# A residual add one slot later, row scales on one engine, and two normalisations moved

## The edit

GpSimd adds tile u-1 to its rows of x in slot u, between the two products of tile u, instead of tile u at the end of slot u. VectorE alone makes the row scales: a reciprocal of the maxima, then a multiplication by 127; ScalarE's division of the maxima falls away, and the factor 1/127 goes into the column scales. VectorE's row sums stand ahead of the product that leaves PSUM. Rows 8 and 9 are normalised at the end of ScalarE's slot -1, no longer at the end of its fill and inside the slot.

```diff
 # ScalarE, slot
+                first = isinstance(u, int) and u == -1
-                if live(u, 10):
+                if live(u, 10) and not first:
                     normalise(u, r)
...
+                for v, q in split_tiles(u, r) if first else []:
+                    normalise(v, q)
                 for v, q in split_tiles(u, r):
                     split_upper(v, q)
-                if live(u, 6):
-                    row_scales(u, r)
 # ScalarE, fill
-                act.copy(rscale[:, :], F_ps[:, :]).then_inc(rscale_ready, 1)
+                act.activation(rscale[:, :], F_ps[:, :], ACT.Copy, scale=1.0 / INT8_MAX).then_inc(rscale_ready, 1)
                 upper_wvo(3)
-                normalise(*of(8, 10))
 # VectorE
             def row_inverses(u, r):
...
+                    wait(dve, amax_done, u + 7)
+                    dve.reciprocal(arec[:, gs, ja - 1:ja + 1], amax[:, ga, ja - 1:ja + 1]).then_inc(arec_done, 1)
+            def row_steps(u, r):
...
+                    wait(dve, arec_done, pairs(u, r, 6) + 1)
+                    dve.tensor_tensor(linv[:, gs, ja - 1:ja + 1], arec[:, gs, ja - 1:ja + 1], steps_127[:, ja - 1:ja + 1],
+                                      ALU.mult).then_inc(linv_done, 1)
             def slot(u, r):
+                if live(u, 12):
+                    row_sums(u, r)
                 if live(u, 0) and not ending(u):
                     product_back(u, r)
...
-                if live(u, 12):
-                    row_sums(u, r)
+                if live(u, 12):
+                    wait(dve, bn_part, u + 13)
                 if live(u, 5):
                     scan(u, r)
                 if live(u, 12):
-                    wait(dve, bn_part, u + 13)
+                    row_moments(u, r)
                 if live(u, 5):
                     mix_r_in(u, r)
                     mix_v_in(u, r)
-                if live(u, 12):
-                    row_moments(u, r)
...
                     lower_half_v(u, r)
+                if live(u, 6):
+                    row_inverses(u, r)
                 if live(u, 1) and not closing(u):
                     gate_v(u, r)
                 if live(u, 6):
-                    row_inverses(u, r)
+                    row_steps(u, r)
 # GpSimd
+            def add_rows(u, r):
+                wait(pool, prod_done, u + 1)
+                pool.tensor_tensor(x_sb[:, r % RING, :], x_sb[:, r % RING, :], sf[:, r % 2, :], ALU.add).then_inc(out_done, 1)
             def slot(u, r):
+                factors = live(u, 12) and (r + 12) % 2 == 1
                 if live(u, 0) and not ending(u):
                     wait(pool, sf_done, u + 1)
                     pool.tensor_tensor(sf[:, r % 2, :], sf[:, r % 2, :], f1[:, r % 2, :], ALU.mult).then_inc(silu_done, 1)
+                if not isinstance(u, int) or u > 0:
+                    add_rows(u - 1, r - 1)
                 if live(u, 0) and not ending(u):
                     wait(pool, p2_done, u + 1)
                     wait(pool, silu_done, u + 1)
                     pool.tensor_tensor(sf[:, r % 2, :], sf[:, r % 2, :], p2[:, r % 2, :], ALU.mult).then_inc(prod_done, 1)
+                if factors:
+                    row_variances(u, r)
                 if live(u, 5):
                     lower_r(u, r)
-                if live(u, 12) and (r + 12) % 2 == 1:
-                    row_variances(u, r)
+                if factors:
+                    row_roots(u, r)
                 for v, q in split_tiles(u, r):
+                    if isinstance(u, int) and u < 0:
+                        pool.wait_ge(xn_done, v + 11)
                     split_lower(v, q)
-                if live(u, 12) and (r + 12) % 2 == 1:
-                    row_roots(u, r)
-                if live(u, 0) and not ending(u):
-                    wait(pool, prod_done, u + 1)
-                    pool.tensor_tensor(x_sb[:, r % RING, :], x_sb[:, r % RING, :], sf[:, r % 2, :], ALU.add).then_inc(out_done, 1)
-                if live(u, 12) and (r + 12) % 2 == 1:
+                if factors:
                     row_shifts(u, r)
```

More of the change, by code:

```diff
@@ L80, in mixer_kernel @@
         amax = sb("amax", [P, 2, GT])
-        lscale = sb("lscale", [P, GS, GT])
+        arec = sb("arec", [P, GS, GT])
         linv = sb("linv", [P, GS, GT])
@@ L107, in mixer_kernel @@
         eps = sb("eps", [P, GT])
+        steps_127 = sb("steps_127", [P, GT])
         zero = sb("zero", [P, 1])
@@ L173, in mixer_kernel @@
         rstd_step, rstd_done = sem("rstd_step"), sem("rstd_done")
-        xn_done, amax_done, lscale_done, linv_done = sem("xn_done"), sem("amax_done"), sem("lscale_done"), sem("linv_done")
+        xn_done, amax_done, arec_done, linv_done = sem("xn_done"), sem("amax_done"), sem("arec_done"), sem("linv_done")
         y_done, q_done = sem("y_done"), sem("q_done")
@@ L549, in scale_rows @@
                 act.activation(y[:, r % 2, :], xn[:, (g % 2) * GT + j, 0:H], ACT.Copy, scale=linv[:, g, j:j + 1]).then_inc(y_done, 1)
[L551 to L556, removed]
             def rhs_magnitudes():
@@ L609, in fill @@
                 normalise(*of(3, 10))
-                row_scales(*of(1, 6))
                 act.wait_ge(mix_ready, 1)
@@ L636, in fill @@
                 mix_x_v(*of(2, 5))
-                row_scales(*of(3, 6))
                 act.wait_ge(inverse_spread, 1)
@@ L674, in _ @@
             dve.memset(eps[:, :], EPS)
+            dve.memset(steps_127[:, :], INT8_MAX)
             dve.memset(xn[:, :, H:H + 1], 1e-12)
@@ L779, in row_inverses @@
             def row_inverses(u, r):
+                ja, ga, gs = (r + 6) % GT, ((r + 6) // GT) % 2, ((r + 6) // GT) % GS
+                if ja % 2 == 1:
+                    wait(dve, amax_done, u + 7)
+                    dve.reciprocal(arec[:, gs, ja - 1:ja + 1], amax[:, ga, ja - 1:ja + 1]).then_inc(arec_done, 1)
+            def row_steps(u, r):
                 ja, gs = (r + 6) % GT, ((r + 6) // GT) % GS
                 if ja % 2 == 1:
-                    wait(dve, lscale_done, pairs(u, r, 6) + 1)
-                    dve.reciprocal(linv[:, gs, ja - 1:ja + 1], lscale[:, gs, ja - 1:ja + 1]).then_inc(linv_done, 1)
+                    wait(dve, arec_done, pairs(u, r, 6) + 1)
+                    dve.tensor_tensor(linv[:, gs, ja - 1:ja + 1], arec[:, gs, ja - 1:ja + 1], steps_127[:, ja - 1:ja + 1],
+                                      ALU.mult).then_inc(linv_done, 1)
             def product_back(u, r):
@@ L791, in product_back @@
                 F_bank = XT_ps[0] if ending(u) else F_ps
-                dve.scalar_tensor_tensor(out=f1[:, r % 2, :], in0=F_bank[:, :], scalar=lscale[:, (r // GT) % GS, r % GT:r % GT + 1],
+                dve.scalar_tensor_tensor(out=f1[:, r % 2, :], in0=F_bank[:, :], scalar=amax[:, (r // GT) % 2, r % GT:r % GT + 1],
                                          in1=rscale[:, :], op0=ALU.mult, op1=ALU.mult).then_inc(f1_done, 1)
@@ L889, in fill @@
                 row_inverses(*of(1, 6))
+                row_steps(*of(1, 6))
                 fold_maxima(1)
@@ L905, in fill @@
                 row_inverses(*of(3, 6))
+                row_steps(*of(3, 6))
                 mix_r_in(*of(3, 5))
```

## What the kernel has to compute

```python
xn = layernorm(x)
# recurrent branch: state runs along the sequence
new_state = xn_t + state * d                 # d = exp(-exp(time_decay))
v_in = xn * time_mix_v + prev * (1 - time_mix_v)
r_in = xn * time_mix_r + prev * (1 - time_mix_r)
s = sigmoid(r_in @ Wr.T) * ((v_in @ Wv.T) @ Wo.T)
# int8 branch
lhs_scale = max(amax(|xn|, row), 1e-12) / 127
rhs_scale = max(amax(|rhs|, column), 1e-12) / 127
q = round(xn / lhs_scale) @ round(rhs / rhs_scale)
g = silu(q * lhs_scale * rhs_scale)
out = x + s * g
```

## The kernel as it stood

| what | value |
|---|---|
| time, median of 3 runs | 833.96 us (832.63 to 835.18) |
| profiled execution: its own time, its span | 833.85 us, 831.8 us |
| busy share: TensorE, VectorE, ScalarE, GpSimd | 97%, 94%, 94%, 91% |
| busy in 600 to 700 us: TensorE, VectorE, ScalarE, GpSimd | 99.9, 97.5, 98.5, 96.8 us |
| first matmul of R of two tiles in a row | 401.77 and 407.81 us |
| ScalarE's sigmoid of R, 98 tiles apart | 100.41 and 698.74 us |
| end of the fill on ScalarE: idle, waiting for GpSimd's row factors | 3.23 us |
| ScalarE's mix waits for the turned halves | 7.4 us in 17 waits, the longest 1.4 |
| chain that ended last: GpSimd, DMA, issue, TensorE | 54%, 15%, 14%, 10% |

### Profiler output for the unedited kernel

The page is one execution under the profiler, slowest core; times in us unless marked ns, Lnnn a source line. Parts: engine busy times, 40 slices in busy tenths (PEclk is TensorE's granted clock), DMA queues, the critical chain, the costliest instruction groups (busy, mean ns, idle before and its releaser), DMA issues.

```text
span 831.8 us, 14504 instructions
## 1 busy us (share of the span) xinstructions
PE 808.6 (97%) x3709; PEld 366.2 (44%) x3709; DVE 779.2 (94%) x1258; ACT 779.0 (94%) x1360; POOL 760.6 (91%) x900
## 2 busy tenths in 40 slices
PE   3999999999999999999999999999999999999998
PEld 3544444444444444444444444444444444444444
DVE  7989999999999999999999999999999999999973
ACT  6989999999999999999999999999999999999862
POOL 2669999999999999999999999999999999999885
PEclk9999999999999999999999999999999999999999
DMA  9247877877777777767777777777777777776421
GB/s 323 70 116 187 177 198 191 188 194 194 196 189 194 196 189 195 197 184 198 200 194 190 189 202 186 199 197 192 191 191 201 188 196 194 188 191 159 127 72 56
DMA packets 252802, 151.34 MB, mean 182 GB/s; under 512 B 202460, under 2 KB 202728, under 8 KB 252776
## 3 DMA queue, kind: packets, MB, share of 16 engines
q1 hardware_dynamic: 252752, 151.05, 68.5%
q10 hardware_dynamic: 24, 0.01, 0.0%
HBM read 37.75 MB, written 65.01 MB: 124 GB/s over the span
## 4 chain that ended last, share of the span: by engine, by line
POOL 54%; DMA 15%; issue 14%; PE 10%; ACT 5%; SPq 1%; DVE 1%; POOLq 1%; ACTq 0%; DVEq 0%
POOL gate L981 14%; POOL gate L985 12%; POOL r_lo L935 11%; DMA xT<-split_rows 8%; DMA split_rows<-halves 6%; POOL x_sb L996 6%; POOL halves L975 4%; POOL rstd L957 4%; ACT gate L573 1%; PE R_ps L427 1%; PE R_ps L429 1%; PE R_ps L428 1%; PE VO_ps L429 1%; PE F_ps L441 1%; PE VO_ps L428 1%
## 5 line engine op out<-in xcount | busy, mean ns | idle before, releaser
L427 PE MATMUL R_ps<-wr_hi,r_hi 128*128 128x512 f16 x512 | 194.0, 379 | 5.4 <-ACT gate L577 2.4
L429 PE MATMUL R_ps<-wr_hi,r_lo 128*128 128x512 f16 x512 | 194.0, 379 | 0.0
L428 PE MATMUL R_ps<-wr_lo,r_hi 128*128 128x512 f16 x512 | 194.0, 379 | 0.0
L427 PE MATMUL VO_ps<-wvo_hi,v_hi 128*128 128x512 f16 x512 | 193.6, 378 | 0.3 <-DVE gate L816 0.2
L428 PE MATMUL VO_ps<-wvo_lo,v_hi 128*128 128x512 f16 x512 | 193.6, 378 | 0.0
L429 PE MATMUL VO_ps<-wvo_hi,v_lo 128*128 128x512 f16 x512 | 193.6, 378 | 0.0
L985 POOL TENSOR_TENSOR gate<-gate 128x512 f32<-128x512 f32 x127 | 162.0, 1276 | 18.2
L981 POOL TENSOR_TENSOR gate<-gate 128x512 f32<-128x512 f32 x127 | 161.9, 1275 | 16.9 <-ACT gate L573 15.9
L996 POOL TENSOR_TENSOR x_sb<-x_sb,gate 128x512 f32<-128x512 f32 x127 | 162.0, 1275 | 0.3
L736 DVE TENSOR_TENSOR_SCAN state<-XT,state,xT 128x512 f32<-128x512 f32 x120 | 153.4, 1279 | 6.1 <-ACT W L521 5.6
L935 POOL TENSOR_TENSOR r_lo<-r,r_hi 128x512 f16<-128x512 f32 x128 | 148.7, 1161 | 9.8 <-ACT r_hi L526 9.8
(11 more groups left out here) (130 smaller groups left out, 1241.3 us busy)
## 6 DMA issues: line engine op xcount, KB each, us to landing
x_sb<-in_L_attn_x_dram SPq DMA_DIRECT2D x128, 256.0 KB, 2.8
out_dram<-x_sb SPq DMA_DIRECT2D x127, 256.0 KB, 2.5
split_rows<-halves SPq DMA_DIRECT2D x120, 256.0 KB, 2.2
yT<-y SPq DMA_TRANSPOSE x128, 2.4
xT<-split_rows SPq DMA_TRANSPOSE x120, 3.3
gate<-in_L_attn_Wo_dram SPq DMA_DIRECT2D x1, 1024.0 KB, 8.1
state<-in_L_attn_Wv_dram SPq DMA_DIRECT2D x1, 1024.0 KB, 10.6
gate<-in_L_attn_Wr_dram SPq DMA_DIRECT2D x1, 1024.0 KB, 12.7
```

What stands on the lines that cost most here:

```text
L427: pe.matmul(bank[:, out], hi[:, g, c, cols], w_hi[:, c, out], start=(c == 0), stop=False)
L428: pe.matmul(bank[:, out], hi[:, g, c, cols], w_lo[:, c, out], start=False, stop=False)
L429: last = pe.matmul(bank[:, out], lo[:, g, c, cols], w_hi[:, c, out], start=False, stop=(c == HC - 1))
```

## Forecast, written ahead of the run

GpSimd's row and the split halves' way through DRAM alternate as limit; a group takes 8.5 + 18.2 = 26.7 us instead of 24.4, over 29 groups +66 us, less 3 of fill: 897 us, 8 in 10 between 858 and 912.

## Measured

The kernel now needs 14.2% more time.

The changed kernel takes 951.82 us (median; 950.85 to 953.24) where the kernel before, timed beside it, takes 833.30 us: a ratio of 1.1422, 95% interval 1.1394 to 1.145, 118.5 us more. Of the page after, these lines answer to the table of before: busy time, the chain that ended last, and the three groups with the new waits (the last field is the idle time just before them and what ended it).

What follows compares the result with a forecast made beforehand.

Steps and rivals of the forecast that it cites:

- The late transposes: SyncE, once in four tiles: store waiting for the add delays transposes to about 3.95 us; next sigmoid 8.5 us, not 6.19.
- The other three slots of a group: Slots of a four-tile group without the late transposes: 18.2 us together, added to 8.5 for 26.7 us a group.
- this loop through ScalarE: VectorE's row sums between the gate product and the product the sigmoid waits for: estimated at 6.1 to 6.3 us.
- The fill: Before the steady tiles: some 3 us of ScalarE's idle time at its end goes, taking 3 us off the total.
- The rival: Transposes' lateness absorbed, only GpSimd's shorter chain counts: about 110 tiles gain 0.065 us each, fill 3: 824 us; faster given 0.08.
- the small waits: On GpSimd: 0.5 us from sigmoid's end to next product, and products 1.42 us apart for 1.28 us of work; the change takes them.

## Afterwards

### Why the prediction was wrong in size and right in direction

The work goes through the engines in slots, one tile each, and four slots make a group. The main cause of the slowdown, 833.3 to 951.8 us, is where the residual add was put. With the add of a tile back at the end of GpSimd's slot, and all else as changed, the kernel took 854.4 us instead of 951.8: 97 of the 118 us. It acts in two ways, and each was shown by leaving the add late and mending that way alone. SyncE stores a tile after its add and issues the transposes of the split halves only behind that store; with the store moved to a place where its add is over (and x loaded one tile later, which that place needs), the kernel took 907.8 us, 44 us less. And the add pushes GpSimd's subtraction `r_lo` (it makes the low halves of r) under VectorE's multiplication of the row scales by 127, which reads two inputs from SBUF and ends only when `r_lo` ends; with the 127 in PSUM the kernel took 915.8 us, 36 us less. The 17 us between these two and 97 were not taken apart.

Point by point:

- The late transposes were forecast as a mechanism and in size: once in four slots, the add would come after two of GpSimd's operations, the store behind it, the transposes of the halves at about 3.95 us after ScalarE's sigmoid, and the next sigmoid at 8.5 us. Measured: 3.66 and 8.48 us in the group read closely, 8.36 us in the median. One sum in it was off by little: 0.63 and two operations of 1.28 us make 3.19 and not 3.25 us for the end of the add, and 3.20 was measured.
- The other three slots of a group are the step that failed. The prediction gave them 18.2 us, which is what they took before the change; they took 7.01 + 6.08 + 6.99 = 20.1 us in the median. The 1.9 us more in each of 29 groups are 55 us, as much as lies between the 897 us forecast and the 952 measured. Two terms were missing from the sum.
- The larger missing term is the multiplication of the row scales, which the prediction did not price at all. It replaced a division on ScalarE of 0.20 us, and it took 0.83 us in the median, in every second slot. With its 127 in PSUM it took 0.145 us and the three slots 18.6 us: 1.5 of the 1.9 us. The kernel before pointed at the danger: VectorE's steady operations with two tensor inputs each took one of them from PSUM, and even the scan's decay rate had been copied there.
- The smaller one was named and then left at nothing. VectorE's row sums now stand between the gate product and the product that the sigmoid waits for, and the prediction estimated this loop through ScalarE at 6.1 to 6.3 us a slot, but its 18.2 us for three slots hold no such rise. With the 127 in PSUM the three slots took 6.31, 6.09 and 6.21 us, 0.4 us a group more than 18.2. With add and operand mended, putting VectorE's order back gained 7.0 us (853.8 to 846.8).
- The fill, which loads and scales the weights before the first slot, was forecast to gain 3 us. ScalarE's sigmoid of R came at 43.24 instead of 48.59 us in its first slot, but at 60.14 instead of 61.35 in the third: 1.2 us were left.
- The rival, in which the shorter GpSimd row brings the pace to TensorE's, didn't come: GpSimd did stop being the limit (54% of the chain before, 9% after), but SyncE's and VectorE's waits took its place. Of the small waits that the prediction hoped to take from GpSimd, one was misread: the 0.5 us between a sigmoid's end and GpSimd's next product were filled by GpSimd's own work on the row factors (0.19 and 0.20 us, at 411.52 and 411.80 in the kernel before), and not spent waiting for ScalarE. The 1.42 us between the starts of two products of 1.28 us did go: product, add and product now start 1.23 us apart in the median.

Of the 118 us some 12 are not attributed by a run: with the add, the operand and VectorE's order all put back the kernel still took 846.8 us against 835.2 beside it. They lie in the slot in which ScalarE's mix waits for the turned halves (6.74 us in the median, 6.14 before); the mix still waits 23.5 us for them against 7.4 before. GpSimd's roots for the row factors (0.69 us) now stand ahead of its split of the rows into halves; that this is the reason was only argued.

### What to carry to other kernels

Before an operation is moved to a later place in its engine's order, look at who waits for its result, and what stands behind that waiter in its own queue: here a store that nobody needed soon held back transposes that ScalarE needed at once. A small operation is costed with its neighbours on the other engine: two inputs from SBUF on VectorE can cost as long as what GpSimd is running, here 0.83 us for what took 0.15. A move that unloads the limiting engine has to be followed through every program order it touches, as the gain (GpSimd's two products and its add packed 1.2 us apart) was real and, in this kernel, worth nothing.

### What the runs showed of the hardware

VectorE's multiplication of 128x2 elements took 0.15 us with one input in PSUM and, with both in SBUF, 0.80 to 0.95 us in the executions read closely when GpSimd's `r_lo` (128x512, 1.16 us) was running; from 40 us on, 61 of its 62 executions in the changed kernel ended within 0.03 us of the end of an `r_lo`. The Trainium skill, page "SBUF — State Buffer", section "SBUF: two separate sides", says that VectorE and GpSimd share a pair of SBUF ports under an exclusive lock, and that a VectorE operation with two SBUF inputs contends for it with a GpSimd operation that reads SBUF. By that rule the multiplication has to wait as it did, and one operand in PSUM frees it; the traces agree (0.83 us against 0.145). The page also says that the lock is held for the whole instruction. In one place the measurement differs: with the add put back, the same multiplication, both inputs in SBUF, ran in 0.15 us at 405.35 while GpSimd's power on 128x2 elements, which also reads two inputs from SBUF, was shown from 405.08 to 405.78; so not every operation of GpSimd that is shown as running held VectorE up, as far as the rough spans of GpSimd tell.
